# The first 64 tiles of a graph layer gathered raw from x and normalised in place, one-hots two groups ahead, five staging slots

**Profile.** One profiled execution on the slowest core, in us unless ns is written; L12 is line 12 of the kernel. 1 busy time (PEld: TensorE's weight loads), 2 busy tenths in 40 slices (PEclk: granted clock), 3 DMA queues, 4 the chain that ended last, 5 costly groups with the idle time before them and its releaser, 6 DMA issues.

```text
span 2261.2 us, 35804 instructions
## 1 busy us (share of the span) xinstructions
PE 1672.8 (74%) x6729; PEld 1128.5 (50%) x6730; DVE 957.0 (42%) x3949; ACT 364.2 (16%) x1114; POOL 1594.7 (71%) x1687
## 2 busy tenths in 40 slices
PE   0058778878878777788778778778787887777876
PEld 0035545545555545555555555555554555555544
DVE  8444334434434434443433433443443434434434
ACT  2601111111111111111111111111111111111112
POOL 0067777777777777777777777777777777777770
PEclk9999999999999999999999999998998999999997
DMA  6775555555555555555555555555555555555542
GB/s 234 276 189 158 156 155 155 150 159 155 155 158 154 156 159 150 161 157 149 159 155 155 156 150 161 157 160 149 159 157 151 161 149 158 161 147 161 154 123 61
DMA packets 361302, 357.81 MB, mean 158 GB/s; under 512 B 250208, under 2 KB 303776, under 8 KB 361120
## 3 DMA queue, kind: packets, MB, share of 16 engines
q0 software_dynamic: 81888, 231.06, 34.7%
q1 hardware_dynamic: 218768, 69.94, 12.4%
q10 hardware_dynamic: 60464, 55.28, 7.3%
HBM read 329.65 MB, written 26.48 MB: 157 GB/s over the span
## 4 chain that ended last, share of the span: by engine, by line
POOL 62%; issue 21%; PE 8%; DMA 3%; DVE 1%; POOLq 0%; ACT 0%; DVEq 0%; ACTq 0%
POOL ring L281 62%; PE acc_banks L361 4%; DMA ring<-h_table,src_all 2%; PE agg_bank L313 1%; PE agg_bank L319 1%; PE y_bank L295 1%; PE z_bank L295 1%; PE acc_banks L369 0%; POOLq L277 0%; PE z_bank L305 0%; ACT xs L437 0%; DMA h_table<-xs 0%; PE st_bank L330 0%; POOLq L279 0%; ACT r_bank L411 0%
## 5 line engine op out<-in xcount | busy, mean ns | idle before, releaser
L281 POOL DMA_INDIRECT ring<-h_table,src_all x1664 | 1586.0, 953 | 527.2 <-issue 519.6
L361 PE MATMUL acc_banks<-ring,onehot 128*128 128x320 f32 x3328 | 1112.2, 483 | 518.8 <-issue 310.0
L361 PEld LDWEIGHTS acc_banks<-ring,onehot 128*128 128x128 f32 x3328 | 659.9, 209 | 933.5 <-issue 773.7
L670 DVE TENSOR_SCALAR onehot<-iota,dst_rel 128x128 f32<-128x128 f32 x1664 | 360.6, 303 | 249.2 <-issue 200.7
L480 DVE TENSOR_TENSOR w<-agg_bank,h_late 128x256 f32<-128x256 f32 x103 | 43.7, 424 | 953.8 <-PE agg_bank L319 953.8
L399 ACT ACTIVATE uT<-z_bank,fp 128x128 f32<-128x128 f32 x200 | 80.6, 453 | 1482.0 <-PE z_bank L305 1482.0
L313 PE MATMUL agg_bank<-wm,ST 128*128 128x256 f32 (+1 forms) x594 | 166.4, 401 | 0.0
L313 PEld LDWEIGHTS agg_bank<-wm,ST 128*128 128x128 f32 (+1 forms) x594 | 106.5, 192 | 54.9 <-issue 34.6
L319 PE MATMUL agg_bank<-wl,u 128*128 128x256 f32 x408 | 118.5, 414 | 6.3 <-DVE z L518 6.3
L295 PEld LDWEIGHTS y_bank<-u,wl 128*128 128x128 f32 x808 | 108.8, 196 | 5.6
L295 PE MATMUL y_bank<-u,wl 128*128 128x128 f32 x808 | 109.0, 279 | 0.0
(11 more groups left out here) (109 smaller groups left out, 919.1 us busy)
## 6 DMA issues: line engine op xcount, KB each, us to landing
ring<-edges SPq DMA_DIRECT2D x208, 256.0 KB, 3.7
ring<-h_table,src_all POOLq DMA_INDIRECT x1664, 2.8
h_late<-h_table ACTq DMA_DIRECT2D x103, 128.0 KB
x_late<-x ACTq DMA_DIRECT2D x103, 128.0 KB
h_in<-h_table ACTq DMA_DIRECT2D x100, 128.0 KB
xs<-x POOLq DMA_DIRECT2D x14, 896.0 KB, 6.5
h_table<-xs SPq DMA_DIRECT2D x14, 896.0 KB, 4.2
out<-o ACTq DMA_DIRECT2D x98, 128.0 KB
```

The lines of the kernel that those rows point to most:

```text
L281: nc.gpsimd.indirect_dma_start(out=ring[:, k * G + j, 0:D], out_offset=None, in_=h_table, in_offset=bass.IndirectOffsetOnAxis(ap=src_all[: ...
L361: return nc.tensor.matmul(acc_of(at), onehot[:, (k % OG) * G + j, :], ring[:, k * G + j, :], start=False, stop=True, skip_group_check=True)
L670: op = nc.vector.tensor_scalar(onehot[:, (k % OG) * G + j, :], iota[:, :], dst_rel[:, bass.ds(g * G + j, 1)], None, ALU.is_equal)
```

**Old kernel.**

| What | us |
|---|---|
| time, median of 3 runs | 2260.93 (2260.06 to 2261.74) |
| the profiled execution, its own time | 2263.02 |
| its span in the trace | 2261.2 |
| TensorE busy | 1672.8 (74%) |
| GpSimd busy | 1594.7 (71%) |
| VectorE busy | 957.0 (42%) |
| ScalarE busy | 364.2 (16%) |

**Reference program.**

```python
h = relu(layernorm(x))                       # eps 1e-5
msg = concat([h[src], edges], -1) @ W_message
agg = segment_sum(msg, dst)                  # 12,500 nodes
t = layer_norm(relu(agg) + h, scale, bias)   # eps 1e-6
t = t + relu(t @ W0 + b0)
t = t + relu(t @ W1 + b1)
t = t + (t @ W2 + b2)
out = x + layer_norm(h + t, scale, bias)
```

**Modification.** The first 8 groups (64 tiles) are gathered from `x` instead of `h_table`, with no wait for the table, and normalised where they lie in the ring. Each of these "raw" units follows a chunk of the table, from chunk 3 on, in the programs of VectorE and ScalarE. Scratch tiles that lay in the ring move elsewhere. The loads of x go from GpSimd's queue to SyncE's, with five slots instead of four, and the load of `src` goes first. SyncE issues the first edges between its stores. The one-hots are made two groups ahead, the first 16 during the first stage. The first pass is written out ahead of the loop of passes (there is one pass with these inputs), and two loops get a hint on their back edge.

```diff
-XS = 4
+XS = 5
+AHEAD = 2
...
+    UNITS = []
+    for n in range(NX):
+        UNITS.append(("chunk", n))
+        if 3 <= n < 3 + RG:
+            UNITS.append(("raw", n - 3))
+    UNITS += [("raw", k) for k in range(max(NX - 3, 0), RG)]
...
         @block.sync
+            sp.dma_start(src_all[:, :, :].rearrange("p g j -> p (g j)"), src[0]).then_inc(src_in, 16)
+            load_x(0)
             sp.dma_start(last_i[:, :], dst[P - 1:P, :].partition_broadcast(P)).then_inc(last_in, 16)
             sp.dma_start(dst_i[:, :], dst).then_inc(dst_in, 16)
-            sp.dma_start(src_all[:, :, :].rearrange("p g j -> p (g j)"), src[0]).then_inc(src_in, 16)
+            for n in range(1, XS):
+                load_x(n)
             for n in range(NX):
                 s = n % XS
                 sp.wait_ge(h_ready, n + 1)
                 sp.dma_start(h_rows[:, n * XB:(n + 1) * XB, :], xs[:, s, :, :]).then_inc(h_stored[s], 16)
+                if n < RG:
+                    load_edges(n, 0, n + 1)
+                if n >= 1 and n - 1 + XS < NX:
+                    sp.wait_ge(h_stored[(n - 1) % XS], 16 * ((n - 1) // XS + 1))
+                    load_x(n - 1 + XS)
...
         @block.gpsimd
-            for n in range(NX):
-                s = n % XS
-                if n >= XS:
-                    pool.wait_ge(h_stored[s], 16 * (n // XS))
-                pool.dma_start(xs[:, s, :, :], x_rows[:, n * XB:(n + 1) * XB, :]).then_inc(x_in[s], 16)
...
             pool.wait_ge(src_in, 16)
+            for g in range(RG):
+                pool.wait_ge(group_free, g + 1)
+                gather(g, x, [raw_in[g]] * PAIRS)
+            for s in range(XS):
+                pool.wait_ge(h_stored[s], 16 * len(range(s, NX, XS)))
+            for g in range(RG, NG):
+                pool.wait_ge(group_free, g + 1)
+                gather(g, h_table, landed(g))
...
+            def group(p, i, k, raw):
...
+                pe.wait_ge(onehots, p * NG + g + 1)
+                if raw:
+                    pe.wait_ge(raw_ready, k + 1)
...
+            for k in range(RG):
+                group(0, 0, k, True)
+            with nc.Fori(1, ROUNDS, engines=[mybir.EngineType.PE], hint_back_edge=True) as i:
+                for k in range(RG):
+                    group(0, i, k, False)
...
+            def x_to_h(u):
+                kind, n = UNITS[u]
+                act.wait_ge(x_norm_ready, u + 1)
+                for k in range(XB if kind == "chunk" else G):
+                    at = xs[:, n % XS, k, :] if kind == "chunk" else ring[:, n * G + k, 0:D]
+                    op = nc.scalar.activation(at, at, ACT.Relu, scale=x_rstd[:, u % 2, k:k + 1], bias=x_shift[:, u % 2, k:k + 1])
+                op.then_inc(h_ready if kind == "chunk" else raw_ready, 1)
...
+            def x_moments(u):
+                kind, n = UNITS[u]
+                count = XB if kind == "chunk" else G
+                if kind == "chunk":
+                    dve.wait_ge(x_in[n % XS], 16 * (n // XS + 1))
+                else:
+                    dve.wait_ge(raw_in[n], 16 * G)
...
+            for j in range(AHEAD * G):
+                op = nc.vector.tensor_scalar(onehot[:, j, :], iota[:, :], dst_rel[:, j:j + 1], None, ALU.is_equal)
+                if j % G == G - 1:
+                    op.then_inc(onehots, 1)
+            for u in range(4, len(UNITS)):
+                x_moments(u)
...
-                        dve.wait_ge(group_free, p * NG + g + 1 + RG - OG)
+                        dve.wait_ge(group_free, p * NG + g + 1 + AHEAD + RG - OG)
                         for j in range(G):
-                            op = nc.vector.tensor_scalar(onehot[:, (k % OG) * G + j, :], iota[:, :],
-                                                         dst_rel[:, bass.ds(g * G + j, 1)], None, ALU.is_equal)
+                            op = nc.vector.tensor_scalar(onehot[:, ((k + AHEAD) % OG) * G + j, :], iota[:, :],
+                                                         dst_rel[:, bass.ds((g + AHEAD) * G + j, 1)], None, ALU.is_equal)
```

More of the change, by code:

```diff
@@ L39, in build @@
     NX = NB // XB
+    UNITS = []
[4 more added lines that the diff above has]
+    UNITS += [("raw", k) for k in range(max(NX - 3, 0), RG)]
+    WIDE = max(XB, G)
     PAIRS = G // PT
@@ L69, in build @@
         dst_f = sb("dst_f", [P, T])
-        dst_rel = sb("dst_rel", [P, T])
+        dst_rel = sb("dst_rel", [P, T + AHEAD * G])
         blk = sb("blk", [P, T + 1])
         xs = sb("xs", [P, XS, XB, D])
-        flat = ring[:, :, :].rearrange("p j f -> p (j f)")
+        flat = onehot[:, :, :].rearrange("p j f -> p (j f)")
         dst_i = flat[:, 0:T].bitcast(I32)
         last_i = flat[:, T:2 * T].bitcast(I32)
[L77 to L80, removed]
+        below = dst_rel[:, 0:T]
+        visit_rows = sb("visit_rows", [P, 7, D])
+        rel_blk = visit_rows[:, :, :].rearrange("p j f -> p (j f)")
+        rel = rel_blk[:, 0:T]
+        blk_i = rel_blk[0:1, 0:T + 1].bitcast(I32)
         zero_w = sb("zero_w", [P, P], BF16)
@@ L109, in build @@
         at_g = sb("at_g", [1, NG])
[L111 to L119, removed]
+        x_stats = sb("x_stats", [P, WIDE, 6])
+        x_mv = sb("x_mv", [P, 2, WIDE, 2])
+        x_var = sb("x_var", [P, WIDE])
+        x_std = sb("x_std", [P, 2, WIDE])
+        x_y = sb("x_y", [P, WIDE])
+        x_t = sb("x_t", [P, WIDE])
+        x_u = sb("x_u", [P, WIDE])
+        x_rstd = sb("x_rstd", [P, 2, WIDE])
+        x_shift = sb("x_shift", [P, 2, WIDE])
         x_eps = sb("x_eps", [P, 1])
@@ L130, in build @@
         h_in = sb("h_in", [P, D])
[L131 to L134, removed]
+        h_late = visit_rows[:, 0, :]
+        x_late = visit_rows[:, 1, :]
+        xb = visit_rows[:, 2, :]
+        v = visit_rows[:, 3, :]
         z = sb("z", [P, D])
@@ L138, in build @@
         u2 = sb("u2", [P, 2 * P])
-        w0 = sb("w0", [P, D])
-        w = sb("w", [P, D])
-        scaled = sb("scaled", [P, D])
+        w0 = visit_rows[:, 4, :]
+        w = visit_rows[:, 5, :]
+        scaled = visit_rows[:, 6, :]
         o = sb("o", [P, D])
@@ L185, in build @@
         keys_ready = sem("keys_ready")
+        raw_in = [sem(f"raw_in{k}") for k in range(RG)]
+        raw_ready = sem("raw_ready")
         gathered = [sem(f"gathered{q}") for q in range(RG * PAIRS)]
@@ L233, in _, with load_x, load_edges @@
         def _(sp):
+            def load_x(n):
+                sp.dma_start(xs[:, n % XS, :, :], x_rows[:, n * XB:(n + 1) * XB, :]).then_inc(x_in[n % XS], 16)
+            def load_edges(k, i, count):
+                sp.wait_ge(group_free, count)
+                sp.dma_start(ring[:, k * G:(k + 1) * G, D:F], edges[0, :, bass.ds((i * RG + k) * G, G), :]
+                             ).then_inc(edges_in[k], 16)
+            sp.dma_start(src_all[:, :, :].rearrange("p g j -> p (g j)"), src[0]).then_inc(src_in, 16)
+            load_x(0)
             sp.dma_start(last_i[:, :], dst[P - 1:P, :].partition_broadcast(P)).then_inc(last_in, 16)
             sp.dma_start(dst_i[:, :], dst).then_inc(dst_in, 16)
-            sp.dma_start(src_all[:, :, :].rearrange("p g j -> p (g j)"), src[0]).then_inc(src_in, 16)
+            for n in range(1, XS):
+                load_x(n)
             for n in range(NX):
@@ L240, in _ @@
                 sp.dma_start(h_rows[:, n * XB:(n + 1) * XB, :], xs[:, s, :, :]).then_inc(h_stored[s], 16)
+                if n < RG:
[3 more added lines that the diff above has]
+                    load_x(n - 1 + XS)
+            for k in range(NX, RG):
+                load_edges(k, 0, k + 1)
+            with nc.sync.Fori(1, ROUNDS) as i:
+                for k in range(RG):
+                    load_edges(k, i, i * RG + k + 1)
             sp.wait_ge(tables, 1)
             passes = numbers(nc.sync, registers(nc.sync, 1), whole, 0, NB)[0]
[L244 to L250, removed]
+            with nc.sync.If(passes > 1):
+                with nc.sync.Fori(1, passes) as p:
+                    with nc.sync.Fori(0, ROUNDS) as i:
+                        for k in range(RG):
+                            load_edges(k, i, p * NG + i * RG + k + 1)
+                nc.sync.nop()
             sp.wait_ge(out_stored, 16 * (NB + LAG + 1))
@@ L262, in _, with gather @@
             nc.gpsimd.iota(block_start_i[:, :], pattern=[[P, NB]], base=0, channel_multiplier=0).then_inc(iotas, 1)
-            for n in range(NX):
-                s = n % XS
-                if n >= XS:
-                    pool.wait_ge(h_stored[s], 16 * (n // XS))
-                pool.dma_start(xs[:, s, :, :], x_rows[:, n * XB:(n + 1) * XB, :]).then_inc(x_in[s], 16)
-            pool.wait_ge(src_in, 16)
+            def gather(g, rows, semaphores):
+                for j in range(G):
+                    nc.gpsimd.indirect_dma_start(
+                        out=ring[:, g % RG * G + j, 0:D], out_offset=None, in_=rows,
+                        in_offset=bass.IndirectOffsetOnAxis(ap=src_all[:, g, j:j + 1], axis=0),
```

(147 more changed lines are left out.)

2 lines of the change are left out of this document (removed).

**Outcome.** The edit saved 2.3% of the run time.

The kernel after the change takes 2206.84 us (median of 4 runs, 2205.18 to 2212.01) against 2260.49 us before in the same comparison. The ratio is 0.9768, with a 95% interval of 0.975 to 0.9787.

What follows compares the result with a forecast made beforehand. The prediction took GpSimd's 1,664 serial gathers to set the end. From 2260.9 us it took off 80.5 for gathers moved ahead and added 28 for a later start: 2208 us, 8 times in 10 between 2196 and 2228.

Steps and rivals of the forecast that it cites:

- 64 gathers leave the stream, 80.5 us: GpSimd's stream behind the table: 64 gathers read x while the table is made, removing 64 x 1.258 = 80.5 us.
- The start of the stream moves by 28 us: First stage: VectorE's added 48 us, about 20 filling its waits for x, start h gathers 28 us later, near 147 us.
- ScalarE "has room": First stage: ScalarE gets 64 x 0.585 = 37 us of added work and can take it.
- The prices: First stage, per raw tile: 0.411 + 0.154 us on VectorE and 0.585 us on ScalarE.
- a way to lose: First stage: DMA contention and bad VectorE-ScalarE handover delay the table to near 210 us, total about 2271 us; slower given 0.04.
- The one-hots two groups ahead count for nothing: TensorE's operands: making them ahead takes a wait off TensorE, which is not the limit, so no time was counted.
- The later start that the prediction allowed for ring slots: Start of the stream: TensorE, with eight groups ready, may hold back GpSimd's ring slots for a few us.
- The end behind the last gather is left alone, some 50 us: Kernel's end: some 50 us of tiles and block visits follow the last gather, and the change does not alter them.

**Why the prediction was right, and where its steps were not.**

The kernel got faster because GpSimd's stream of gathers behind the table sets the end, and 64 of its 1,664 steps were moved ahead of it. That is shown: with the raw groups (the 64 tiles gathered from x) taken out alone, and the rest of the change kept, the time was 0.22% above the kernel before, against 2.32% below it with them. The raw groups are thus worth 0.0254 of 2260.5 us, 57 us. The same difference without the loop hints (0.9994 against 0.9739) is 58 us. Without the raw groups, all else in the change brings nothing net.

The prediction was 2208 us and the measurement 2206.84. The terms fared less well than the sum:

- **64 gathers leave the stream, 80.5 us.** Right: 1,599 steps were left, and the raw gathers were over at 96 us, well ahead of the stream. The steps themselves were taken as unchanged at 1.258 us and measured 1.261, which gave back 5.5 us. Of these, 2.35 are a single long wait for a ring slot. What lengthens the rest is not settled: gathers of over 1.0 us are more frequent (152 of 1,600 against 107 of 1,664), spread over the whole stream, and the runs with another part undone show 1.259 to 1.264 us.
- **The start of the stream moves by 28 us, by VectorE's added work, and ScalarE "has room".** This step was mis-sized, and the engine it named was not the last limit. The start moved by 14.1 us, from 118.9 to 133.0. ScalarE had no room: from 54.6 to 127.4 us it worked without a wait, and its Relus hold 54% of the chain of waits up to there, against 9% for VectorE's moments. It got 32.2 us of Relus and 2.1 of roots more; its waits for VectorE fell from 59.4 to 41.1 us, which took up 18.3 of these 34.3, and the rest is about the later start. VectorE still counts ahead of that stretch: with no one-hots made in the first stage ScalarE's stretch began 2.5 us earlier and ended 2.6 us earlier. The prices were too high as well, since mean lengths of records that overlap were added up. Busy time over count, from the same rows, gives 0.387 + 0.083 us for one tile's moments and 0.504 for its Relu, 30 and 32 us for 64 tiles in place of 36 and 37; measured were 29.6 and 32.2. I had also set DMA traffic down only as a way to lose. In fact, with the 64 tiles gathered but used without normalising, the start was at 126.8 us against 111.3 with no raw groups, 15.5 us later, and the normalising added 6.2. Against these 21.7 us the rest of the change (the fifth slot, the loads on another queue, the order of the first loads) gave 7.6: 118.9 to 111.3 us with no raw groups. 21.7 - 7.6 = 14.1.
- **The DMA engines.** By the profile's count their share was 0.94 from 10 to 50 us after the change, 0.90 from there to 75 and 1.05 up to 100. Loads of x took 9.7 us to land (median), against 6.5 before and 8.5 with the raw groups alone taken out, so a part of the rise is not the gathers'. Loads, stores and edges come from SyncE's queue here and the gathers from GpSimd's. The Trainium skill's page "DMA: Bandwidth & Descriptors", section "Issuing engines are not separate DMA queues", says that such DMAs run on the same 16 DMA engines and interleave, whoever started them; by the 15.5 us, this case agrees.
- **The one-hots two groups ahead count for nothing.** Wrong. At the start of the stream they let TensorE use up two ready groups during the first stage. With one-hots not made ahead, the table was stored by 128.7 us, yet the first table gather was held by a full ring until 140.7 us, 7.7 us later than after the change. The time was 0.9781 of before against 0.9768, a difference that the intervals do not settle. The later start that the prediction allowed for ring slots was a single wait of 2.65 us.
- **The end behind the last gather is left alone, some 50 us.** Wrong by 4.5 us: 55.2. The change put hints on the back edges of two loops, and without them the end is 50.9 us. With the hint TensorE stands for 3.3 us at the exit from its loop (2.6 to 3.3 us in all five kernels with hints, no gap in the three without), ahead of work that nothing else covers, and does the next visit at a lower clock: six matmuls took 2.83 us against 1.65. The kernel without hints took 2203.15 us, a ratio of 0.9739 against 0.9768; these two intervals just overlap, but the pair without raw groups (0.9994 against 1.0022) is apart, by 6.3 us. On the cause, the Trainium skill's page "Runtime: NRT & Kernel Launch", section "Instruction fetch mechanics", says that a taken branch to code outside the fetched window has to fetch it before execution goes on. Whether the exit of a hinted loop is that case no run here shows; they show the gap and that it goes with the hint.

So the start came out 14 us better than forecast, and steps and end 10 us worse. That makes 2204.5 us; the remaining 2 us are that the profiled execution before, from which the terms come, was 2.1 us above its median. The main term, 80.5 us, was right, but that the sum lies 1.2 us from the measurement is luck: two misses cancelled. The range, 2196 to 2228 us, was wide enough for either of them alone.

**What to carry to other kernels.**

Where one engine's stream sets the end, count its steps and look at what can be issued ahead of the point where the stream has to wait; then ask which of the idle engines and queues in that earlier stretch becomes the next limit, as the idle time that is filled is free and only the rest moves the start. A buffer that is filled ahead is worth only as much as its user can empty before the stream begins, so prepare that user's other operands as well. The loop hint cost some 6 us here, at the loop's exit; behind the last loop no other engine's work covers such a gap.

**What the hardware showed that I had not expected.**

- TensorE's granted clock in the first stage. After the change it runs 34 matmuls between 50 and 100 us, then none, and from 100 to 125 us it is granted 0.50, that is 1.2 GHz. The kernel before, with no such burst, shows 1.00 over the same stretch, also with no matmuls in it:

```profile
100.00:125.00 25.00, 0.00 (x0) 0.00 (x0) 19.65 (x117) 25.00 (x56) 0.00 (x0) 0.50 0.54 206
```

```profile
100.00:125.00 25.00, 0.00 (x0) 0.00 (x0) 9.57 (x45) 10.56 (x22) 4.90 (x5) 1.00 0.83 261
```

  This 1.00 does not mean that TensorE is ready at full speed. In the kernel with one-hots not ahead, which also shows 1.00 up to its first tiles at 132.4 us, the first seven matmuls took 764 ns each (mean) and those from 140 us on 433 ns, of the same shape. And the burst itself, at 62.9 us after the change and at a recorded 1.00, took 7.31 us for its first 16 matmuls and 4.57 for the next 16. So durations tell more here than the recorded clock of an engine that has done almost nothing.

  After the change the first visit ran at the lower level: its six matmuls took 3.06 us at 146.4 us, against 1.65 us in the kernel with one-hots not ahead, whose TensorE came to it from 16 us of matmuls with one gap of 0.92 us. GpSimd's one long wait for a slot, 2.65 us, falls behind this visit; that the clock made it was not tried, and the kernel without hints, with the same burst and 2.30 us for the six matmuls, had no such wait.
- With loads of x, stores of the table and raw gathers at once, the DMA engines moved up to 390 GB/s over 25 us (raw groups not normalised, 75 to 100 us), where the stream of gathers moves some 155.
